# Where the semaphores of a finished stage are cleared

## What was changed

The block of line 156 goes. POOL's reset and clears are put into its list between the block of the closing stage and the next block, without a barrier of their own, so that the other engines can go on into the next stage meanwhile. A stage's semaphores are given back for new use only when a later block has been opened and a new stage opens (`later`, `free`), so the next stage works on others. For POOL's transfers there are two sets of eight semaphores; each stage that closes with such transfers switches to the other set (`turn`).

```diff
+class Cleared:
+    def __init__(self):
+        self.waiting, self.blocks, self.turn = [], 0, 0
+        self.sets = []
+    def block(self, nc):
+        self.blocks += 1
+        return nc.Block()
+    def later(self, held):
+        self.waiting.append((self.blocks, held))
+    def free(self):
+        ready = [held for at, held in self.waiting if at < self.blocks]
+        self.waiting = [(at, held) for at, held in self.waiting if at >= self.blocks]
+        for held in ready:
+            held.close()
...
-    def borrow(self, sems):
+    def borrow(self, numbers):
+        sems = self.cleared.sets[self.cleared.turn][numbers]
         self.sems.extend(s for s in sems if s not in self.sems)
         self.pool_dmas = True
         return sems
...
-def stage(nc, tag):
+def stage(nc, S, tag):
     with ExitStack() as ctx:
-        a = Alloc(nc, ctx, tag)
+        S.cleared.free()
+        a = Alloc(nc, ctx, S.cleared, tag)
         yield a
-        with nc.Block() as block:
-            @block.gpsimd
-            def _(pool):
-                if a.pool_dmas:
-                    pool.dma_reset()
-                for s in a.sems:
-                    pool.sem_clear(s)
+        if a.pool_dmas:
+            nc.gpsimd.dma_reset()
+            S.cleared.turn = 1 - S.cleared.turn
+        for s in a.sems:
+            nc.gpsimd.sem_clear(s)
+        S.cleared.later(a.held)
...
-        with nc.Block() as block:
+        with S.cleared.block(nc) as block:
...
-        landed = a.borrow(S.pool_dma[0:BODY])
+        landed = a.borrow(slice(0, BODY))
```

More of the change, by code:

```diff
@@ L124, in __call__, with __init__ @@
         self.eng.wait_ge(self.sem, self.base + self.n)
+class Cleared:
[12 more added lines that the diff above has]
+            held.close()
 class Alloc:
-    def __init__(self, nc, ctx, tag=""):
-        self.nc, self.ctx, self.tag, self.sems = nc, ctx, tag, []
+    def __init__(self, nc, ctx, cleared, tag=""):
+        self.nc, self.ctx, self.cleared, self.tag, self.sems, self.held = nc, ctx, cleared, tag, [], ExitStack()
         self.pool_dmas = False
@@ L138, in sem @@
     def sem(self, name):
-        s = self.ctx.enter_context(self.nc.semaphore(self.tag + name))
+        s = self.held.enter_context(self.nc.semaphore(self.tag + name))
         self.sems.append(s)
         return s
-    def borrow(self, sems):
+    def borrow(self, numbers):
+        sems = self.cleared.sets[self.cleared.turn][numbers]
         self.sems.extend(s for s in sems if s not in self.sems)
@@ L188, in constants @@
     S.zeros = g.sb("zeros", [P, P + 1])
-    S.pool_dma = [g.sem(f"pool_dma{n}") for n in range(8)]
-    with stage(nc, "co_") as a, nc.Block() as block:
+    with stage(nc, S, "co_") as a, S.cleared.block(nc) as block:
         iota_i = a.sb("iota_i", [P, P], I32)
@@ L247, in edges @@
     S.carry_b = g.sb("carry_b", [HEADS, CH])
-    with stage(nc, "ed_") as a:
+    with stage(nc, S, "ed_") as a:
         pad_i = a.sb("pad_i", [1, 128], I32)
@@ L598, in __init__ @@
         self.S, self.rec, self.rec_at = S, rec, rec_at
-        self.scattered = a.borrow(S.pool_dma[2:6])
+        self.scattered = a.borrow(slice(2, 6))
         self.count = [0] * 4
@@ L709, in __init__ @@
         self.S, self.H, self.k_tab, self.q_at, self.tiles, self.chunks = S, H, k_tab, q_at, tiles, chunks
-        self.landed = a.borrow(S.pool_dma[0:4])
-        self.q_placed = a.borrow(S.pool_dma[4:5])[0]
+        self.landed = a.borrow(slice(0, 4))
+        self.q_placed = a.borrow(slice(4, 5))[0]
     def __call__(self, pool):
@@ L736, in edge_softmax @@
     H2 = 2 * H
-    with stage(nc, tag) as a:
+    with stage(nc, S, tag) as a:
         q_rows = a.sb("q_rows", [CK, KB, P, H2])
@@ L1173, in __init__ @@
             a.sem(n) for n in ("kt_added", "kt_keyed", "kt_q_kept", "kt_k_kept", "kt_k_stored"))
-        self.q_placed = a.borrow(S.pool_dma[0:8])[0]
+        self.q_placed = a.borrow(slice(0, 8))[0]
         self.landed_before = 16 * PAIR * (PAIRS // 8)
@@ L1394, in mix0 @@
     C6 = 6
-    with stage(nc, "m0_") as a:
+    with stage(nc, S, "m0_") as a:
         h = a.sb("h", [P, C6, N])
@@ L1401, in mix0 @@
         weights_in = a.sem("weights_in")
-        with stage(nc, "m0a_") as b:
+        with stage(nc, S, "m0a_") as b:
             keys = KeyGather(S, b, HEADS, k_tab, q_at, range(0), range(EARLY_KEYS))
@@ L1562, in _ @@
                     pipeline(pe, (0, turn), (1, convolve))
-        with stage(nc, "m0b_") as b:
+        with stage(nc, S, "m0b_") as b:
             fx_stored = b.sem("fx_stored")
@@ L1768, in gnn_first @@
     width = HEADS * HID
-    with stage(nc, "g1_") as a:
+    with stage(nc, S, "g1_") as a:
         w = a.sb("w4", [P, 4, 2, width])
@@ L1777, in gnn_first @@
         gconst = a.sb("gconst", [P, 2])
-        with stage(nc, "g1w_") as b:
+        with stage(nc, S, "g1w_") as b:
             OC, MIDDLE = width // P, 10
@@ L1854, in _ @@
                     dve.tensor_tensor(gconst[:], gate_ps[:, 0:2], gb[:, 0, :], ALU.add)
-        with stage(nc, "g1t_") as b:
+        with stage(nc, S, "g1t_") as b:
             xn = [b.sb(f"xn{s}", [TP, D]) for s in range(2)]
@@ L1874, in gnn_first @@
             late_kept = b.sem("late_kept")
-            q_placed = b.borrow(S.pool_dma[4:5])[0]
-            with nc.Block() as block:
+            q_placed = b.borrow(slice(4, 5))[0]
+            with S.cleared.block(nc) as block:
                 @block.gpsimd
@@ L2211, in gnn0 @@
     S.gss = g.sb("gss", [TP, NT])
-    with stage(nc, "gn_") as a:
+    with stage(nc, S, "gn_") as a:
         S.ex = a.sb("ex", [P, CH, HEADS])
@@ L2218, in gnn0 @@
         W512 = HEADS * HID
-        with stage(nc, "re_") as r:
+        with stage(nc, S, "re_") as r:
             S.rec, S.rec_at = r.sb("rec", [P, CH, REC]), r.sb("rec_at", [P, CH], I32)
@@ L2222, in gnn0 @@
                       A["L0_gnn_gate_b2"], A["W1"], A["W1_T"], A["L0_gnn_q1"], A["L0_gnn_k1"])
-        with stage(nc, "kg1_") as b:
+        with stage(nc, S, "kg1_") as b:
             S.fx = b.sb("fx", [TP, NT, D])
@@ L2233, in gnn0 @@
             table, k_tab, q_at = (S.table, S.k_tab, S.q_at) if layer == 1 else (S.table3, S.k_tab3, S.q_at3)
-            with stage(nc, f"w{n}_") as b:
+            with stage(nc, S, f"w{n}_") as b:
                 k = b.sb("k", [TP, NT, 2, next_H])
@@ L2245, in gnn0 @@
         edge_softmax(nc, S, "s3_", S.q_at3, 1, records=RECS_AT[2:4])
-        with stage(nc, "w4_") as b:
+        with stage(nc, S, "w4_") as b:
             h3 = b.sb("h3", [P, 1, N + P])
@@ L2254, in add_gnn0 @@
 def add_gnn0(nc, S):
-    with stage(nc, "c0_") as a:
+    with stage(nc, S, "c0_") as a:
         root, asked, step_s, made = a.sem("root"), a.sem("asked"), a.sem("step"), a.sem("made")
         norm = RowNorm(S, a)
-        with nc.Block() as block:
+        with S.cleared.block(nc) as block:
             @block.scalar
@@ L2298, in moe @@
     MOE_RECS = 40
-    with stage(nc, "mo_") as a:
+    with stage(nc, S, "mo_") as a:
         late_rec, late_at = a.sb("late_rec", [P, LATE, REC]), a.sb("late_at", [P, LATE], I32)
@@ L2302, in moe @@
         weight = a.sb("weight", [TP, NT])
-        with stage(nc, "mor_") as b:
+        with stage(nc, S, "mor_") as b:
             gw, gb = b.sb("gw", [P, 2, EX]), b.sb("gb", [TP, EX])
@@ L2315, in moe @@
             rows_ready = b.sem("rows_ready")
-            sent = b.borrow(S.pool_dma[6:7])[0]
+            sent = b.borrow(slice(6, 7))[0]
             pre_ps, tot_ps = b.ps("pre", [TP, 512]), b.ps("tot", [TP, 512])
@@ L2438, in _ @@
                     pe.matmul(tot_ps[:, 0:NT * EX], S.ones[0:TP, 0:TP], hots, start=True, stop=True).then_inc(summed, 1)
-        with stage(nc, "moe_") as b:
+        with stage(nc, S, "moe_") as b:
             FC = FF // P
@@ L2455, in moe @@
             out_mm = [b.sem(f"out_mm{s}") for s in range(2)]
-            stored = b.borrow(S.pool_dma[0:2])
+            stored = b.borrow(slice(0, 2))
             records = RecordScatter(S, b, late_rec, late_at)
@@ L2541, in _ @@
                         pool.wait_ge(stored[s], 16 * (EX // 2))
-        with stage(nc, "mog_") as b:
+        with stage(nc, S, "mog_") as b:
             y = b.sb("y", [TP, NT, D])
@@ L2550, in moe @@
                 b.sem(n) for n in ("limits", "weighted", "cleared", "masked", "picked", "added"))
-            landed = b.borrow(S.pool_dma[0:PART])
+            landed = b.borrow(slice(0, PART))
             norm = RowNorm(S, b)
             parts = NT // PART
-            with nc.Block() as block:
+            with S.cleared.block(nc) as block:
                 @block.gpsimd
@@ L2629, in attention_sums @@
     loaded = a.sem("loaded")
-    with stage(nc, "lak_") as b:
+    with stage(nc, S, "lak_") as b:
         visits = BucketVisits(S, a, b)
@@ L3033, in depth_feed_forward @@
     w_dram = nc.dram_tensor("depth_weights", [N], F32, kind="Internal").ap()
-    with stage(nc, "df_") as a:
+    with stage(nc, S, "df_") as a:
```

(6 more changed lines are left out.)

## The program it belongs to

```python
xn = _layernorm(x)
x = x + _L0_gnn_ref(xn, ...) + _L0_mix_ref(xn[None], ...)[0]
x = x + _L0_ffn_ref(_layernorm(x)[None], ...)[0]
xn = _layernorm(x)
x = x + _L1_gnn_ref(xn, src, dst, edge_weight, ...) + _L1_mix_ref(xn[None], ...)[0]
x = x + _L1_ffn_ref(x, ...)
return x

def _rgat(x, src, dst, etype, W, Q, K, b, heads, out_ch, n):   # three times in _L0_gnn_ref
    xw = jnp.einsum('ni,rio->rno', x, W)
    out_i, out_j = xw[etype, dst], xw[etype, src]
    alpha = jax.nn.leaky_relu(out_i @ Q + out_j @ K, SLOPE)
    alpha = _segment_softmax(alpha, dst, n)
    msg = (out_j.reshape(-1, heads, out_ch) * alpha[..., None]).reshape(-1, heads * out_ch)
    return jax.ops.segment_sum(msg, dst, num_segments=n) + b
```

## Where the time went without the edit

| what | value |
|---|---|
| time, median of 3 runs (lowest to highest) | 5052.6 us (5051.85 to 5062.2) |
| the profiled execution: time, span in the trace | 5051.31 us, 5049.5 us |
| granted TensorE clock, mean | 0.822 |
| busy: PE, PE's weight load, DVE, ACT, POOL | 3411.2, 2793.9, 2672.6, 1451.6, 3038.4 us |
| blocks that clear (line 156) | 31 |
| clearing instructions (line 163), resets (line 161) | 437, 15 |

### One profiled run, no edit

How to read it: one execution, slowest core, us unless ns; L and a number is a source line. 1 busy time by engine, 2 the same in 40 slices (tenths; PEclk the granted TensorE clock), 3 DMA queues, 4 the chain that set the end, 5 groups by cost and what they waited for, 6 DMA issues and landing times. The chain is left out here.

```text
span 5049.5 us, 70658 instructions
## 1 busy us (share of the span) xinstructions
PE 3411.2 (68%) x19402; PEld 2793.9 (55%) x19402; DVE 2672.6 (53%) x6370; ACT 1451.6 (29%) x3132; POOL 3038.4 (60%) x3068
## 2 busy tenths in 40 slices
PE   3896566627878697168886844444549718999879
PEld 2664455516777554067776743333425415777658
DVE  7462477677666164676663553333400065666567
ACT  0112233204444210034443002222201113666523
POOL 0014677667777577767775757777367722777720
PEclk9898799859999698589996765555569859999979
DMA  3122000016777443167775314222132122333310
GB/s 117 33 68 50 3 10 10 10 49 197 211 211 211 108 102 76 24 187 211 211 212 104 108 59 106 53 52 54 49 90 89 47 73 76 105 105 105 105 43 26
DMA packets 293747, 475.29 MB, mean 94 GB/s; under 512 B 125056, under 2 KB 174283, under 8 KB 292727
## 3 DMA queue, kind: packets, MB, share of 16 engines
q0 software_dynamic: 151008, 319.22, 23.8%
q1 hardware_dynamic: 126246, 132.76, 8.9%
q10 hardware_dynamic: 16130, 19.20, 1.2%
HBM read 406.90 MB, written 65.16 MB: 93 GB/s over the span
## 5 line engine op out<-in xcount | busy, mean ns | idle before, releaser
L1085 POOL DMA_INDIRECT a_x<-table,row_src x1248 | 1185.9, 950 | 435.7 <-issue 286.1
L1135 PE MATMUL a_sums<-a_mask,a_x 128*128 128x128 f32 x7488 | 1084.6, 301 | 512.7 <-issue 357.5
L1135 PEld LDWEIGHTS a_sums<-a_mask,a_x 128*128 128x128 f32 x7488 | 975.4, 209 | 622.3 <-issue 383.4
L721 POOL DMA_INDIRECT gn_ex<-k_tab,row_src x800 | 772.0, 965 | 304.4 <-issue 247.7
L1099 DVE SCALAR_TENSOR_TENSOR a_mask<-a_iota,rel,gn_ex 128x512 f32<-128x512 f32 (+1 forms) x1248 | 708.1, 609 | 1.2 <-issue 1.1
L1148 ACT COPY gn_h_t<-a_sums 128x508 f32 x832 | 485.9, 584 | 585.4 <-PE a_sums L1135 585.3
L986 POOL DMA_INDIRECT a_x<-support,la_s_row x464 | 443.4, 956 | 260.5 <-issue 139.5
L605 POOL DMA_INDIRECT s_rec<-mo_late_rec,mo_late_at x272 | 268.2, 986 | 156.6 <-issue 81.9
L1110 DVE TENSOR_TENSOR gn_h_t<-gn_h_t,a_sums 128x4 f32 x832 | 133.6, 161 | 356.9 <-ACT gn_h_t L1148 345.3
L1045 PE MATMUL a_sums<-a_x,a_mask 128*125 128x256 f32 x928 | 261.1, 408 | 56.0 <-DMA a_x<-support,la_s_row 50.4
L2195 PE MATMUL p_rows<-w_w,gn_h_t 128*125 128x512 f32 (+1 forms) x800 | 256.2, 486 | 43.0 <-PEq L156 43.0
(11 more groups left out here) (605 smaller groups left out, 6024.4 us busy)
## 6 DMA issues: line engine op xcount, KB each, us to landing
p_kl_lo<-lo_rows SPq DMA_DIRECT2D x112, 250.0 KB
a_x<-table,row_src POOLq DMA_INDIRECT x1248, 3.7
moe_w<-in_L_ffn_w SPq DMA_DIRECT2D x16, 1024.0 KB
gn_ex<-k_tab,row_src POOLq DMA_INDIRECT x800
table<-g1t_rows SPq DMA_DIRECT2D x50, 250.0 KB
table<-p_out ACTq DMA_DIRECT2D x50, 250.0 KB
a_x<-support,la_s_row POOLq DMA_INDIRECT x464, 2.8
h_old<-gn_h_t SPq DMA_DIRECT2D x1, 6250.0 KB, 20.4
```

The costliest lines, as they stand in the source:

```text
L721: pool.indirect_dma_start(S.k_edge[:, c, 0:self.H], None, self.k_tab, bass.IndirectOffsetOnAxis(ap=S.row_src[:, c:c + 1], axis=0)).then_in ...
L1085: pool.indirect_dma_start(x[v % BODY][:, u, :], None, table, bass.IndirectOffsetOnAxis(ap=S.row_src[:, c:c + 1], axis=0)).then_inc(landed[ ...
L1135: last = pe.matmul(sums[:, c % SUMS, h * P:(h + 1) * P], x[v % BODY][:, u, h * HID:(h + 1) * HID], mask[v % MASKS][:, u, h, :], start=True ...
```

## Forecast, written ahead of the run

No engine's work bounds the kernel where the change acts: all five stand still while POOL clears. 38.4 us of waits less 4 us kept back, about 34 us less, gives 5018 us, range 5005 to 5034.

## On the chip

New time over old: 0.994, so faster.

The changed kernel takes 5024.16 us (median of 6 runs, 5013.04 to 5036.89); the kernel before took 5057.72 us in the runs beside it (6 runs, 5051.85 to 5062.2). The ratio is 0.994, with a 95% interval of 0.9924 to 0.9956: the change saves about 33.6 us, and by the interval 22 to 38 us.

The account below looks back on a forecast made before the run.

Parts of the forecast that it names:

- SP's waits in the clearing blocks, 38.4 us: At the clearing blocks between stages: SP waited 38.4 us in 30 waits, 1.28 us each; the change removes this.
- about 34 us: Whole kernel: 38.4 us of waits removed, less about 4 us kept back, saves about 34 us.
- 20.8 us: In the clearing blocks: 437 clears of 38 ns, 16.6 us, and 15 resets of 283 ns, 4.2 us.
- 17.6 us: In the clearing blocks: the rest of SP's wait, put down to gaps between POOL's instructions, drains and the barriers.
- held back 4 us: Second layer's sum over edges, perhaps the experts' gather: POOL's gathers lead, so its clears stay on the path, about 4 us.
- That step: Edge layers: POOL's clears delay nothing, as DVE leads and must first clear a large tile before making masks.
- its strongest rival: 30 boundaries: exposed block entry and slowed first transfers cost 1.6 us each, 48 us, about 5062 us; slower by over 0.2%: 0.03.

Follow-up runs that it names:

- two of variants of it: Changed kernel with an empty block ahead of POOL's reset and clears, ratio 0.9988; changed kernel with the wait put back only between the mixing network's stages, 5013.81 us.
- first profile of the change: The changed kernel itself, profiled in the longest of its six executions, 5036.89 us; its second profile is of a later execution, 5014.61 us.

## Afterwards

### Why the prediction was right

**What was saved.** The prediction said that all engines stand still while POOL clears, that SP's waits in the clearing blocks, 38.4 us, are what the others would get back, and that about 34 us would be left. Measured were 33.6 us (5024.16 us, ratio 0.994, interval 0.9924 to 0.9956). The main cause of the gain is that the other engines no longer wait for POOL's clears. With an empty block put behind the clears, which makes them wait again and leaves all else of the change as it is, the kernel took 5058.23 us against 5059.7 us before, a ratio of 1.0005 (0.9996 to 1.0015): the whole gain hangs on that wait. Between the barriers of the working blocks and the ends of the blocks that follow there are 41.6 us in the trace of before, 41.6 us in that run, and none in the change.

**What the wait was made of.** The prediction put 20.8 us down to the clears and resets by their own durations, and 17.6 us to gaps, drains and barriers. In the trace POOL's clears start 64 ns apart, not 38 ns: 437 of them make 28.0 us, and 15 resets of about 0.31 us with what follows make 4.7 us. About 9 us remain for 31 barriers. A second barrier put back ahead of the clears cost 0.33 us where one stage closes alone; the barriers themselves are thus the small part. In this chain of very short instructions the distance between starts is the price, not the duration. As an outside figure, the Trainium skill ("Runtime: NRT & Kernel Launch", section "The ~15µs preamble/postamble breakdown") gives about 355 ns for one synchronisation pass over the five engines ahead of a kernel. The runs agree with it for a barrier in the middle of a kernel, with 0.33 us.

**What came back.** The prediction held back 4 us, for the sum over edges of the second layer and perhaps the experts, and said that in the edge layers POOL's late start delays nothing, since DVE first clears a large tile before it makes masks. That step was wrong. DVE's clearing does cover the start of the first two edge layers: PE's first matmul comes 15.3 us after it before and after (in the third layer it moved from 7.7 to 9.5 us). But POOL issues 416 gathers in a layer, one every 1.25 us, 520 us of a stage of 586, and doesn't catch up: a start 2.2 us later (2.92 us after the barrier instead of 0.74) is still there at the last gather, 521.6 to 522.7 us after the start of the first edge layer in four profiles with the late start (two of the change, two of variants of it), where it was 519.5 before. That layer took 587.0 to 588.9 us in them instead of 585.6. The first and third layer and the second layer's sum over edges took 1755.0 to 1760.1 us together, against 1750.3 before, so 5 to 10 us came back there. The second edge layer's length can't be read so: it spread from 596.9 to 607.0 us in these four (600.8 before), mostly behind its last matmul. When POOL clears only after it has issued these stages' gathers, the three took 1752.5 us. With every semaphore cleared five times, 112 us more of POOL, the kernel took about 57 us more than the change: about half of such time is hidden, and half sets the end, in the edge layers (9.2 to 11.1 us more in the first, where POOL started 7.7 us later) and in three more stages with POOL transfers, among them the first projection of rows (8 us).

**The way to the other side.** The prediction named as its strongest rival that the second block had covered the engines' way into the next one, and that POOL's resets would slow the first transfers, for 1.6 us a boundary. ACT's idle time between the two parts of the mixing network fell from 2.10 to 0.34 us, to its first instruction, and the edge layers' gathers landed after a median of 3.7 us before and after: nothing of that kind shows there. Something else stood against the gain that was not named: without the wait the second part of that network ran at a granted clock of 0.863 to 0.889 in five profiles and took 412.4 to 422.8 us, and with a wait at its start at 0.904 in three, with 409.6 to 409.8 us. The rise from half clock came no earlier although the stage began earlier: 11.6 to 13.2 us after its start instead of 10.1 to 10.3. The stage was 13.1 us longer than before in the first profile of the change, and 2.7 us in the second; what brings the later falls of the clock stays open. Putting that one wait back cost 1.8 us, and the execution took 5013.81 us against 5014.61 us of the change beside it, one execution each, so no gain is shown for it.

**The sum.** 41.6 us removed, less 16.0 or 5.9 us in the three edge layers and the sum over edges (the second layer's spread included), less 13.1 or 2.7 us in the mixing network, is what the two profiles of the change show in their main parts; the smaller stages moved by up to 3 us either way. The medians give 33.6 us net, so 8 us came back and not 4: the prediction's 34 us came from a base that was 3.2 us too small (38.4 for 41.6) and a return that was too small by about as much. That its two errors stood against each other was luck; that the wait is the cause, and about how large it is, was not. The time itself, 5024.16 us, is 6 us above the forecast of 5018, since that was counted from 5052.6 us, the median of three runs, and the kernel before took 5057.72 us in six.

### What to carry to other kernels

Housekeeping that one engine does inside a barrier is paid by all engines; let it stand in that engine's own list, on resources that nobody else will touch before the next barrier, and only the engine itself pays. Then ask whether that engine paces the next stage from its first instruction to its last: a late start is hidden behind another engine's slow beginning only if the late engine has slack later. If it has none, put the housekeeping behind the engine's last issue, and watch nested closings, where a barrier of the outer stage waits for the housekeeping of the inner one.

### What the runs showed of the hardware

- A semaphore clear lasts 38 ns in the records, but POOL issues one every 64 ns; a reset lasts 283 ns. A bare barrier of all five engines took 0.33 us.
- POOL issued indirect transfers of 128 rows one every 1.25 us (0.95 us busy and 0.30 us between them), and over 416 of them a start 7.7 us later was still 6.7 to 7.8 us at the last one (529.4 us after the stage's start, against 521.6 to 522.7 us in four profiles).
- Where 1.4 to 1.8 us of waiting ahead of a stage were taken away, the granted TensorE clock in the 410 us behind was lower: 0.904 in three profiles with the wait, 0.863 to 0.889 in five without it. TensorE had been idle for 44 to 50 us, and the rise from half clock (1.2 GHz) came 55.2 to 55.6 us after its last matmul in seven of the eight, whether the stage began earlier or later. The Trainium skill ("TensorE: Matmul & The Clock Gate", "Part 1: The HAM clock gate") says that the gate's phase runs free of the kernel, so that the moment of a change of clock differs from run to run. The five profiles without the wait differ as that would have it (412.4 to 422.8 us); but the first rise, counted from the last matmul, differs by only 0.4 us in seven, and the three with the wait agree within 0.2 us, which that alone does not explain.
